# Eight own steps of a memory-attention kernel: token norm, one weight piece and a wait put elsewhere

## The chip, the cores and the metric

The program runs on all 8 cores of one Trainium2 chip, with no traffic between them. Core 2b + part has half of the rows of sequence b (4 sequences of 1024 tokens). The metric is the device time of the slowest core in microseconds, as a median of several executions.

## What is computed

A "Titans" memory attention with 8 heads of 128, then a feed-forward layer whose inputs and weights are quantised to FP4, with a layer norm behind each. Cut to what matters here:

```python
ss = rmsnorm(seq, store_g); keys, values = split(ss @ w_kv)         # chunks of 64 tokens
# per head and chunk: loss = sum(mean((silu(keys @ w0) @ w1 - values)**2) * lr)
surprise = -grad(loss, (w0, w1))
momentum = assoc_scan(mom_gate, surprise); updates = assoc_scan(1 - decay, momentum)
q = rmsnorm(shifted seq, retrieve_g) @ w_q
vals = silu(q @ (w0 + updates[0])) @ (w1 + updates[1])              # weights of q's own chunk
out = (rmsnorm(vals) * (mh_gamma + 1) * gate) @ w_combine
x = layernorm(seq + out)
h = silu(fp4(x) @ fp4(w_gate).T) * (fp4(x) @ fp4(w_up).T)           # fp4: blocks of 16 along the row
x = layernorm(x + fp4(h) @ fp4(w_down).T)
```

## The kernel before

Each engine has its instruction stream written out by hand, and semaphores tie them. The work is cut into 16 steps of one tile of 128 tokens and one group of 4 heads. The first eight (n = 0 to 7, tiles of the other half) only sum gradients. The last eight (n = 8 to 15, r = n - 8, "own steps") keep momentum and updates per chunk, and one step later retrieve with the new weights: r = 0, 1 are the two head groups of own tile 0, and so on. A tail then does the feed-forward layer of four tiles.

TensorE in an own step (loop at L1505): transposes of the activation a1; the next step's hidden product `h1` (L1263); `turn`, transposes of quantised weights or tokens (L1339); `prediction` (L1296); the next step's `keys`; transposes of dp (L1290); `retrieve_x` (L1359), the back product through w1 (L1302), `retrieve_vals` (L1368); `weight_grads` (L1394); `queries` (L1347); transposes of the normalised values; `values`; `combine` (L1382) in three sets of four products, the last of which needs vT_low from VectorE. `h1` waits for the sixth of the eight momentum updates two steps back in its numbering (they read the bank it writes). `keys` and `queries` share the bank b_mix.

VectorE in an own step (loop at L1104): dp (L888); token or weight passes, if the step has any; dh (L1052); the slope for the next step (L833); sum of squares of the retrieved values (L907); then `scan`: momentum (L1019) and updates (L1032) in four parts, with ax (L911), vT_low (L916) and the residual (L925) between them. `ffn_tokens` is a generator, of which `go` takes as many steps as it is told: statistics (L932), aggregate (L935), epsilon (L938), scale (L941, waits for GpSimd's power), then `quantise`: block maximum (L951), two small multiplies (L954, L956; one step), reciprocal (L960), multiply (L963), and behind ScalarE's square three last passes (L967, L970, L975). `quantise_weights` has the steps from the maximum on, seven with eight instructions, for a piece of the weights. `X_AT` puts tile j's tokens at r = 3, 5, 7; the weight pieces are at r = 0, 1, 2, 4. In r = 7 the last three token passes lie in the tail.

GpSimd in an own step: the power for the layer norm (L427, in r = 3, 5, 7, at the front), the power for the retrieved values (L416, L418), the next tile's columns (L400, L402), and four additions W = U + w (L434), each behind two updates. ScalarE: copy of the turned a1 (L677), silu and tanh of h1 (L564, L567), copies of a turn (L597), copy of the keys (L576), copy of the turned dp (L689), squares (L607 for weights, L611 for tokens), the silu of retrieve_x (L621), the square of the values (L625), the copy of the queries (L602).

Of the kernel before, what the change touches and what calls it, by code (L numbers as in the profile page):

```python
# [26 lines left out]
CPT = P // C  # L27
# [18 lines left out]
def titans_attention_then_fp4_ffn(nc, window, own, store_g, retrieve_g, w_kv, w_q, w_step, w_mom, w_decay, w_gate,  # L46
                                  w_combine, mh_gamma, mem_w0, mem_w1, ff_gate, ff_up, ff_down, out):
    ctx = ExitStack()
    with ctx:
# [11 lines left out]
        LAST = STEPS - 1  # L61
# [5 lines left out]
        def group_of(n):  # L67
            return n // PRE if n < N0 else (n - N0) % HG
# [182 lines left out]
        LN_OPS = 2  # L251
# [108 lines left out]
        def _(pool):  # L360
# [61 lines left out]
            def layer_norm_scale():  # L422

                i = norms[0] % 2
                norms[0] += 1
                pool.wait_ge(dve_ve, norms[0])
                nc.gpsimd.tensor_tensor(yrs[i][:, :], yve[i][:, :], neghalf[:, 0:1], ALU.pow).then_inc(pool_ln, 1)  # L427

            def add_w(n, hg, pair):
                for c in range(CPT):  # L430
                    pool.wait_ge(dve_u, 8 * (n - N0) + 4 * pair + 2 * c + 2)
                    h = hg * HPG + 2 * pair
                    u = U_last[:, h:h + 2, :] if c else U_first[:, 2 * pair:2 * pair + 2, :]
                    nc.gpsimd.tensor_tensor(W_v[:, h:h + 2, c, :], u,  # L434
                                            w01[:, None, :].broadcast_to([P, 2, 2 * DH]), ALU.add).then_inc(pool_W, 1)
# [20 lines left out]
            pool.wait_ge(lr_set, 3)  # L456
            for n in range(N0, STEPS):
                hg = group_of(n)
                if n in X_AT:
                    layer_norm_scale()  # L460
                if n > N0:
                    norm_scale(n - 1 - N0)
                if hg == 0 and n + HG <= LAST:
                    load = N0 + (n - N0) // HG + 1
                    pool.wait_ge(pe_v, N0 if load == N0 + 1 else n)
                    load_cur(load)
                add_w(n, hg, 0)
                add_w(n, hg, 1)
            def block_scale(j, s):
                b = slice(FF_HALVES[s][0] // BLK, FF_HALVES[s][1] // BLK)  # L470
                pool.wait_ge(f_hc[j % 2][s], HOPS * (j // 2) + 1)
# [16 lines left out]
        def _(act):  # L488
# [185 lines left out]
            for n in range(N0, STEPS):  # L674
                r = n - N0
                act.wait_ge(pe_a1T, n + 1)
                nc.scalar.activation(turned[:, :], b_T[:, :], ACT.Copy).then_inc(act_a1T, 1)  # L677
                if n == N0:
                    momentum_forward(1)
                if n < LAST:  # L680
                    silu(n + 1)
                if (n, 0) in TURNS:
                    turn((n, 0))
                if n < LAST:
                    keys(n + 1)
                else:
                    queries(r)
                act.wait_ge(pe_dpT, n + 1)
                nc.scalar.activation(turned[:, :], b_T[:, :], ACT.Copy).then_inc(act_dpT, 1)  # L689
                if n in QUANTISED_AT:  # L690
                    square_weights(QUANTISED_AT[n])
                if n < LAST:
                    one_more(n + 1)
                if r >= 1:
                    retrieve_x(r - 1)
                if n in X_AT:
                    square_tokens(X_AT[n])
                if r >= 1:
                    retrieve_sq(r - 1)
                if (n, 1) in TURNS:  # L700
                    turn((n, 1))
                if n < LAST:
                    queries(r)
                if r >= 1:
                    retrieve_vT(r - 1)
# [70 lines left out]
        def _(dve):  # L776
# [327 lines left out]
            for n in range(N0, STEPS):  # L1104
                r = n - N0
                hg = group_of(n)
                output_gradient(n)
                tokens = ffn_tokens(X_AT[n]) if n in X_AT else iter(())
                go(tokens, LN_OPS + 2 + 4)
                if n in QUANTISED_AT:  # L1110
                    go(quantise_weights(QUANTISED_AT[n]))
                if r == 0:
                    dve.wait_ge(act_mid, 4)
                hidden_gradient(n)
                if n < LAST:
                    slope_part(n + 1)
                if r >= 1:
                    retrieve_squares(r - 1)
                scan(n, hg, 0, (0,))
                if r >= 1:  # L1120
                    retrieve_norm(r - 1)
                if n < LAST:
                    go(tokens)
                scan(n, hg, 0, (1,))
                if r >= 1:
                    retrieve_low(r - 1)
                scan(n, hg, 1, (0,))
                if r >= 1:
                    residual(r - 1)
                scan(n, hg, 1, (1,))  # L1130

            def hidden(j, s):
                c0, c1 = FF_HALVES[s]
# [68 lines left out]
        def _(pe):  # L1202
# [302 lines left out]
            for n in range(N0, STEPS):  # L1505
# [3 lines left out]
                    pe.wait_ge(act_vT, r - 1)  # L1509
                    pe.wait_ge(dve_vlow, r - 1)  # L1510
                transpose_heads(a1[n % 2]).then_inc(pe_a1T, 1)
                if n < LAST:
                    h1(n + 1)
                pe.wait_ge(act_a1T, n + 1)
                if (n, 0) in TURNS:
                    turn((n, 0))
                prediction()
                if r >= 2:
                    pe.wait_ge(dve_res, r - 1)
                if n < LAST:  # L1520
# [41 lines left out]
                if n == LAST:  # L1562

                    pe.wait_ge(dve_m, 8 * RLAST + 2)
                    hidden_half(0, 0, 0)
                pe.wait_ge(act_q, r + 1)
                if r == 1:
                    pe.wait_ge(wc_low, H)
                if r >= 1:
# [113 lines left out]
```

## Time and profile before

| | before |
|---|---|
| median of 3 executions | 295.8 us (294.89 to 295.84) |
| profiled execution | 295.73 us |
| its span, slowest core | 293.9 us (core 2; the eight cores 291.2 to 293.9) |
| TensorE busy | 276.0 us (94%) |
| VectorE busy | 229.6 us (78%) |
| ScalarE busy | 127.4 us (43%) |
| GpSimd busy | 108.5 us (37%) |
| chain that ended last | TensorE 67%, VectorE 20%, issue 5% |

The span goes from the first to the last instruction of a core; the rest of the time lies around it. PE is TensorE, PEld its weight loads, DVE VectorE, ACT ScalarE, POOL GpSimd. The chain is followed back from the last instruction, at each step to what released it. The first eight steps take the span up to about 114 us, the own steps from there to about 246 us, the tail the rest.

### The profile page before, as it was taken

Reading aid. Unit: us, or ns where it says so; the run is one execution under the profiler, and the core shown is the slowest. Engines: PE = TensorE matmul, PEld = TensorE weight load, DVE = VectorE, ACT = ScalarE, POOL = GpSimd, SP = SyncE. Lnnn points to the kernel's source line nnn. Section 1 sums busy time; section 2 is a strip of 40 time slices with the busy share of each in tenths; the row PEclk is TensorE's granted clock in tenths of the full one; section 3 lists DMA queues with packets and bytes.
Section 4 is the critical chain, followed back from the end, with each engine's and each line's share of the span. In section 5 each row is a group of like instructions: output and inputs, shape, how many; then the busy total and the mean of one; then the engine's idle time right before and its main releaser. Section 6 shows DMA issues by size and latency. Waiting matters only on the chain.

```text
span 293.9 us, 5438 instructions; the slowest of 8 cores (291.2 to 293.9 us)
## 1 busy us (share of the span) xinstructions
PE 276.0 (94%) x2035; PEld 238.2 (81%) x2035; DVE 229.6 (78%) x518; ACT 127.4 (43%) x322; POOL 108.5 (37%) x135
## 2 busy tenths in 40 slices
PE   7999989999999999989999989999899999897973
PEld 6788878989998999869898988989789877574651
DVE  2557989779668782898889798987939779997583
ACT  3667274675456143334442625334252333533230
POOL 3570945315514201062607344452415445210021
PEclk9999999999999999999999999999999999998987
DMA  5999400000000000000000000000000000000001
GB/s 152 222 312 287 144 0 1 2 0 2 0 2 0 0 3 1 2 0 2 0 2 1 2 0 2 0 0 2 3 0 2 0 3 0 0 3 0 0 18 54
DMA packets 8249, 9.03 MB, mean 31 GB/s; under 512 B 1888, under 2 KB 6688, under 8 KB 8224
## 3 DMA queue, kind: packets, MB, share of 16 engines
q1 hardware_dynamic: 8224, 8.69, 10.3%
q8 instruction: 16, 0.26, 0.4%
q14 instruction: 9, 0.07, 0.1%
HBM read 8.17 MB, written 0.52 MB: 30 GB/s over the span
## 4 chain that ended last, share of the span: by engine, by line
PE 67%; DVE 20%; issue 5%; DMA 2%; ACT 2%; SPq 2%; POOL 1%; POOLq 0%; DVEq 0%
PE bank L1263 17%; PE bank L1326 9%; PE bank L1290 5%; PE bank L1296 4%; PE bank L1302 4%; PE bank L1394 4%; PE bank L1359 4%; PE bank L1347 4%; PE bank L1410 4%; PE bank L1382 3%; PE bank L1368 2%; DMA W<-L_attn_w_kv 2%; PE bank L1588 2%; PE bank L1339 2%; DVE U L1032 2%
## 5 line engine op out<-in xcount | busy, mean ns | idle before, releaser
L434 POOL TENSOR_TENSOR W<-U,w 128x512 f32<-128x512 f32 x32 | 41.2, 1289 | 36.1 <-DVE U L1032 36.1
L1032 DVE SCALAR_TENSOR_TENSOR U<-U,gates,mom 128x256 f32<-128x256 f32 x64 | 31.8, 537 | 0.0
L1019 DVE SCALAR_TENSOR_TENSOR mom<-mom,gates,bank 128x256 f32<-128x256 f32 x64 | 27.6, 473 | 1.5 <-PE bank L1394 1.5
L1263 PE MATMUL bank<-wkv_high,cur_high 128*128 128x512 f32 x64 | 28.1, 438 | 0.8 <-DVE cur_low L815 0.4
L1263 PE MATMUL bank<-wkv_high,cur_low 128*128 128x512 f32 x64 | 25.3, 395 | 0.0
L1263 PE MATMUL bank<-wkv_low,cur_high 128*128 128x512 f32 x64 | 25.2, 394 | 0.0
L416 POOL TENSOR_TENSOR vrs<-vss,neghalf 128x4 f32<-128x4 f32 x8 | 8.3, 1037 | 42.1 <-DVE vss L907 42.1
L1410 PE MATMUL bank<-wgu,raw_gate 128*128 128x320 f32 (+1 forms) x64 | 22.4, 494 | 0.6 <-ACT raw_gate L597 0.6
L400 POOL CAST cur_high<-yT 128x256 fp32r<-128x256 f32 x11 | 6.0, 542 | 40.3 <-PE bank L1263 28.3
L1410 PEld LDWEIGHTS bank<-wgu,raw_gate 128*128 128x128 f32 x64 | 12.2, 202 | 6.9 <-issue 1.7
L1296 PE MATMUL bank<-w,turned 128*128 128x128 f32 x128 | 17.3, 278 | 0.0
L1302 PE MATMUL bank<-w1T,turned 128*128 128x128 f32 x128 | 17.3, 278 | 0.0
L1296 PEld LDWEIGHTS bank<-w,turned 128*128 128x128 f32 x128 | 16.1, 191 | 1.1 <-ACT turned L647 0.3
L1052 DVE SCALAR_TENSOR_TENSOR dh<-dsl,bank 128x512 f32<-128x512 f32 x12 | 8.2, 686 | 11.1 <-PE bank L1302 11.1
L888 DVE TENSOR_TENSOR dp<-bank,lrg 128x512 f32<-128x512 f32 x16 | 11.0, 688 | 7.3 <-PE bank L1296 7.2
L1347 PE MATMUL bank<-yT,wq 128*128 128x128 f32 x128 | 16.3, 280 | 0.0
L602 ACT ACTIVATE qT<-bank 128x512 f32<-128x512 f32 x8 | 4.8, 597 | 26.0 <-PE bank L1347 26.0
L677 ACT ACTIVATE turned<-bank 128x512 f32<-128x512 f32 x8 | 4.8, 598 | 25.8 <-PE bank L1290 25.8
L1302 PEld LDWEIGHTS bank<-w1T,turned 128*128 128x128 f32 x128 | 15.7, 192 | 0.1
L1347 PEld LDWEIGHTS bank<-yT,wq 128*128 128x128 f32 x128 | 14.9, 192 | 0.8
L1359 PEld LDWEIGHTS bank<-qT,W 128*128 128x128 f32 x128 | 15.2, 192 | 0.3 <-issue 0.2
L1359 PE MATMUL bank<-qT,W 128*128 128x64 f32 x128 | 15.3, 271 | 0.0
(200 smaller groups left out, 728.2 us busy)
## 6 DMA issues: line engine op xcount, KB each, us to landing
W<-L_attn_w_kv SPq DMA_DIRECT2D x2, 512.0 KB, 8.4
mom<-L_attn_w_combine SPq DMA_DIRECT2D x1, 1024.0 KB, 14.6
wq<-L_attn_w_q SPq DMA_DIRECT2D x1, 1024.0 KB, 15.9
raw_down<-L_ffn_w_down SPq DMA_DIRECT2D x1, 704.0 KB, 12.6
raw_gate<-L_ffn_w_gate SPq DMA_DIRECT2D x1, 640.0 KB, 8.4
raw_up<-L_ffn_w_up SPq DMA_DIRECT2D x1, 640.0 KB, 8.5
W<-L_attn_w_kv SPq DMA_DIRECT2D x2, 256.0 KB, 3.8
wgu<-window SPq DMA_DIRECT2D x1, 512.0 KB, 6.3
```

Of the source, the lines that this page charges most:

```text
L434: nc.gpsimd.tensor_tensor(W_v[:, h:h + 2, c, :], u, w01[:, None, :].broadcast_to([P, 2, 2 * DH]), ALU.add).then_inc(pool_W, 1)
L1019: nc.vector.scalar_tensor_tensor(out=mom_v[:, h, :], in0=mom_v[:, h, :], scalar=gates_v[:, h, chunk:chunk + 1], in1=dW_bank[pair][c][:, e ...
L1032: nc.vector.scalar_tensor_tensor(out=u_new, in0=u_old, scalar=gates_v[:, H + h, chunk:chunk + 1], in1=mom_v[:, h, :], op0=ALU.mult, op1=AL ...
L1263: ins = mm(dst[:, :], cur_v[load % 2][x][:, k, :], w[y][:, k, c0:c0 + GW], start=(k == 0 and j == 0), stop=(stop and k == KD - 1 and j == ...
L1290: ins = tr(b_T[:, h * DH:(h + 1) * DH], src[:, h * DH:(h + 1) * DH], ident[:, :])
L1296: ins = mm(b_pred[:, hs], turned[:, hs], w01[:, DH:2 * DH], start=False, stop=(h == HPG - 1))
L1302: ins = mm(b_mix[:, hs], turned[:, hs], w1T[:, :], start=True, stop=True)
L1326: ins = mm(sum_bank[s][pair][:, (2 * e + layer) * DH:(2 * e + layer + 1) * DH], left[:, s, hs], right[:, hs], start=(i == 0 and layer == 0 ...
L1347: ins = mm(b_mix[:, h * DH:(h + 1) * DH], wq_v[:, k, c0:c0 + DH], yT_v[:, k, col:col + P], start=(k == 0), stop=(k == KD - 1))
L1359: ins = mm(b_x[:, q], W_v[:, hg * HPG + h, c, 0:DH], qT[hg][:, q], start=True, stop=True)
L1394: ins = mm(dW_bank[pair][c][:, (2 * e + layer) * DH:(2 * e + layer + 1) * DH], left[r, hs], right[r, hs], start=True, stop=True)
L1410: ins = mm(dst[:, 0:c1 - c0], xT[j][:, k, :], wgu[:, k, part * I_FF + c0:part * I_FF + c1], start=(k == 0), stop=(k == KD - 1))
```

## The change

- **VectorE, GpSimd, token norm.** The statistics of a tile's tokens are taken in the step before (r = 2, 4, 6), ahead of the last part of the scan; aggregate and epsilon behind it. GpSimd's power stands in that step between the last two W additions. In r = 3, 5, 7 the scale and all of `quantise` stand between dp and dh (the last three were behind ax, or in the tail). ScalarE's square of the tokens goes ahead of its silu of retrieve_x.
- **First own step.** Its weight piece's first three steps (maximum, small multiplies, reciprocal) go ahead of dp, the others behind it; ScalarE's square goes ahead of the copy of the keys.
- **TensorE.** In r = 1 the next step's `h1` goes behind `prediction`. The wait for the copied queries at the end of r = 0 is dropped, and taken in r = 1 ahead of the next `keys`.

No arithmetic, tile, bank or transfer is changed, and no DMA is moved.

```diff
-            def add_w(n, hg, pair):
-                for c in range(CPT):
+            def add_w(n, hg, pair, chunks=range(CPT)):
+                for c in chunks:
...
             for n in range(N0, STEPS):
                 hg = group_of(n)
-                if n in X_AT:
-                    layer_norm_scale()
                 if n > N0:
                     norm_scale(n - 1 - N0)
...
                 add_w(n, hg, 0)
-                add_w(n, hg, 1)
+                if n + 1 in X_AT:
+                    add_w(n, hg, 1, (0,))
+                    layer_norm_scale()
+                    add_w(n, hg, 1, (1,))
+                else:
+                    add_w(n, hg, 1)
...
+                if r == 0:
+                    square_weights(QUANTISED_AT[n])
                 if n < LAST:
                     keys(n + 1)
...
-                if n in QUANTISED_AT:
+                if r > 0 and n in QUANTISED_AT:
                     square_weights(QUANTISED_AT[n])
                 if n < LAST:
                     one_more(n + 1)
+                if n in X_AT:
+                    square_tokens(X_AT[n])
                 if r >= 1:
                     retrieve_x(r - 1)
-                if n in X_AT:
-                    square_tokens(X_AT[n])
...
+                if r == 0:
+                    piece = quantise_weights(QUANTISED_AT[n])
+                    go(piece, 3)
                 output_gradient(n)
-                tokens = ffn_tokens(X_AT[n]) if n in X_AT else iter(())
-                go(tokens, LN_OPS + 2 + 4)
-                if n in QUANTISED_AT:
+                if n in X_AT:
+                    go(tokens, 1 + 4)
+                    go(tokens)
+                if r == 0:
+                    go(piece)
+                elif n in QUANTISED_AT:
                     go(quantise_weights(QUANTISED_AT[n]))
...
                     retrieve_norm(r - 1)
-                if n < LAST:
-                    go(tokens)
                 scan(n, hg, 0, (1,))
...
                     residual(r - 1)
+                if n + 1 in X_AT:
+                    tokens = ffn_tokens(X_AT[n + 1])
+                    go(tokens, 1)
                 scan(n, hg, 1, (1,))
+                if n + 1 in X_AT:
+                    go(tokens, 2)
...
-                if n < LAST:
+                if n < LAST and r != 1:
                     h1(n + 1)
                 pe.wait_ge(act_a1T, n + 1)
                 if (n, 0) in TURNS:
                     turn((n, 0))
                 prediction()
+                if r == 1:
+                    h1(n + 1)
+                    pe.wait_ge(act_q, r)
...
-                pe.wait_ge(act_q, r + 1)
+                if r >= 1:
+                    pe.wait_ge(act_q, r + 1)
```

## Rows read from the trace of the kernel before

**Rows 1.** Waits of PE, 113 to 135, then 135 to 262 us: total us, times, longest.
```profile
PE bank L1290 <- issue: 0.7, 1, 0.7
PE bank L1394 <- DVE dh L1052: 0.7, 1, 0.7
PE bank L1263 <- issue: 0.4, 1, 0.4
...
PE bank L1382 <- DVE vT_low L916: 1.8, 2, 1.0
PE bank L1290 <- DVE ax L911: 1.2, 2, 0.9
```

**Rows 2.** Timeline, own step 0: start, duration, engine, instruction, idle time before it.
```profile
116.71 0.69 DVE L888 TENSOR_TENSOR dp<-bank,lrg 128x512 f32<-128x512 f32 x1 [1.54 <-PE bank L1296]
...
119.04 0.50 ACT L607 ACTIVATE qm<-qa 128x352 f32<-128x352 f32 x1
...
119.42 1.09 PEld L1302 LDWEIGHTS bank<-w1T,turned 128*128 128x128 f32 x8
...
119.65 1.05 PE L1302 MATMUL bank<-w1T,turned 128*128 128x128 f32 x8
...
121.13 0.68 DVE L1052 SCALAR_TENSOR_TENSOR dh<-dsl,bank 128x512 f32<-128x512 f32 x1
```

**Rows 3.** Timeline, from the end of own step 0 into step 1.
```profile
126.69 0.86 DVE L1019 SCALAR_TENSOR_TENSOR mom<-mom,gates,bank 128x256 f32<-128x256 f32 x2
...
130.30 0.74 ACT L597 ACTIVATE wgu<-bank 128x128 f32<-128x128 f32 x4
```

**Rows 4.** Timeline of POOL, DVE and PE, second half of own step 3.
```profile
171.84 1.27 POOL L434 TENSOR_TENSOR W<-U,w 128x512 f32<-128x512 f32 x1
...
172.46 0.94 DVE L967 SCALAR_TENSOR_TENSOR raw_gate<-qm,raw_gate 128x256 f32<-128x256 f32 x1
...
174.96 0.63 PE L1382 MATMUL bank<-wc_low,vT_high 128*128 128x256 f32 x4
176.55 0.74 PE L1382 MATMUL bank<-wc_high,vT_low 128*128 128x256 f32 x4 [0.96 <-DVE vT_low L916]
```

**Rows 5.** Timeline of DVE, POOL and ACT, from own step 2 into step 3.
```profile
161.93 1.00 DVE L1032 SCALAR_TENSOR_TENSOR U<-U,gates,mom 128x256 f32<-128x256 f32 x2
...
164.83 0.56 POOL L427 TENSOR_TENSOR yrs<-yve,neghalf 128x1 f32<-128x1 f32 x1 [0.54 <-DVE yve L938]
...
165.43 0.41 DVE L941 TENSOR_SCALAR x<-x,ymv,yrs 128x256 f32<-128x256 f32 x1 [0.67 <-POOL yrs L427]
...
166.90 0.42 DVE L963 TENSOR_TENSOR raw_gate<-x,x_inv 128x256 f32<-128x256 f32 x1
...
166.89 0.60 ACT L621 ACTIVATE ax<-bank 128x512 f32<-128x512 f32 x1 [0.57 <-PE bank L1359]
...
167.84 0.69 DVE L1052 SCALAR_TENSOR_TENSOR dh<-dsl,bank 128x512 f32<-128x512 f32 x1 [0.51 <-PE bank L1302]
```

**Rows 6.** Timeline near 29 us: a scalar multiply beside a GpSimd product.
```profile
28.62 1.66 DVE L788 TENSOR_SCALAR wkv_high<-x,sg 128x512 fp32r<-128x512 f32 x2
...
28.79 2.39 POOL L409 TENSOR_TENSOR W<-kk,token_weight 128x512 f32<-128x512 f32 x2 [7.62 <-DVE half_weight L858]
```

**Rows 7.** Timeline of PE, own step 5, between the values and the gradients.
```profile
202.15 0.66 PE L1339 MATMUL bank<-ident,raw_down 128*128 128x128 f32 x4
```

**Rows 8.** Timeline of DVE, ACT and PE at the start of the tail.
```profile
246.50 1.49 DVE L967 SCALAR_TENSOR_TENSOR raw_gate<-qm,raw_gate 128x256 f32<-128x256 f32 x1
...
250.08 1.09 PE L1368 MATMUL bank<-W,ax 128*64 128x128 f32 x16
...
251.38 0.58 ACT L625 ACTIVATE vsq<-bank 128x512 f32<-128x512 f32 x1
```

**Rows 9.** Busy time by stretch, core 2, then core 0; PEclk is third from last.
```profile
268.00:274.00 6.00, 5.42 (x14) 3.11 (x13) 2.63 (x9) 1.78 (x5) 0.29 (x1) 0.72 0.00 0
...
268.00:274.00 6.00, 5.00 (x18) 3.21 (x19) 4.33 (x12) 1.84 (x6) 0.29 (x1) 1.00 0.00 0
```

## Prediction

> **How the profile was read.** First the page: TensorE (PE) is busy 94% of a 293.9 us span, VectorE (DVE) 78%, ScalarE (ACT) 43%, GpSimd (POOL) 37%, and PE has 67% of the chain that ended last. A part of PE's work that starts earlier is therefore worth what it gains, and a part of another engine's only where PE waits for it. So the second view is what PE waited for between 113 us (the first own step) and 262 us [rows 1]: 0.7 us before the first transposes of own step 1 and 0.4 us before its first product ("issue": a semaphore that was the last to come), 0.7 us for dh in own step 0, 1.8 us in two pieces for vT_low, 1.2 us in two pieces for ax. The third view is the timeline of each engine around each of these, to see what is queued where. I number own steps r = 0 to 7; the token work is in r = 3, 5 and 7.
>
> The span is 293.9 us, the execution took 295.73 us, and the median of three is 295.8; so 1.8 us lie outside the span and I take savings in the span one for one. About 0.3% (0.9 us) is what a measurement can tell from no change.
>
> **Own step 0.** In [rows 2] DVE is idle for 1.54 us, from 115.17, before dp starts at 116.71. The passes put in there (three steps, four instructions, between dp's end at 117.40 and the multiply, whose square follows at 119.04) take 1.1 us, so they hide. The multiply follows dp at about 117.32 and ends at 117.85, ACT's square is due at 117.88 instead of 119.04, but now stands ahead of kk and of the transposed dp. ACT's pitch for a square is 0.4 us, for a copy 0.5: kk 118.3, dp's copy 118.8 to 119.4. PE wants that copy at 119.42, where its weight load starts [rows 2]: it just fits, with a bound of 0.1 us lost. The three last passes end at 120.1; dh can start when PE's back product ends at 119.65 + 1.05 = 120.70, not at 121.13 [rows 2]. Worth **0.4 us** to dh and to PE's gradients.
>
> **The seam to own step 1.** The wait for the queries (0.73 us, [rows 1]) goes at r = 0 and appears again in front of the next keys, where it is long over: queries are copied by about 126.2, keys come near 129.6. Queued behind it are keys, dp's transposes and everything of PE; nobody waits. But the hidden product h1 moves behind the prediction. It used to cover ACT's copy of the turned a1 (transposes end, PE goes on with h1). Now PE has nothing between: with everything 0.4 us early, transposes end at 125.97, ACT first copies the queries (125.55 to 126.15), then a1 (to 126.64), so PE's turn starts at 126.68. The 0.4 us wait of h1 was for the sixth momentum update, which ends at 126.69 + 0.86 = 127.55 [rows 3]; behind the prediction that is hidden. Then turn 0.68, prediction 0.89, h1 1.40, keys 1.40 end at 131.05. ACT's copy of the turned weights (0.74 us, [rows 3]) is queued behind both activations of h1, which now end late: h1 ends 129.65, copy from 130.65 to 131.39. PE's transposes of dp wait for it and end at 132.06 instead of 132.71. So of 0.4 + 0.73 + 0.39 us only 0.65 arrive, and dh (DVE is 0.4 us early, not more) leaves **0.6 us**. Bounds: 0.3 if the square in step 0 is late as well, 1.0 if ACT's chain is shorter than I add up.
>
> **Own step 3, what is gained.** In [rows 4] ax is followed by the three last token passes; the first runs beside a GpSimd W addition (171.84 + 1.27 = 173.11) and takes 0.94 instead of 0.42. They hold vT_low, and PE waits 0.96 us: its third set of combine products starts at 176.55 where 0.47 us after the second (174.96) would do, 175.43. That is 1.12 us. Step 5 has the same pattern with the other 0.86 of the 1.8 us [rows 1], 1.0 us counted in this way. With the passes in front of dh both go.
>
> **What is paid for it.** Statistics (0.42, pitch 0.46) go between the last updates of the step before, aggregate and epsilon (0.4) behind them. In [rows 5] the last update ends at 162.93. It starts 0.47 later and then no longer meets the W addition before it, which ends at 162.25, so it takes 0.87 instead of 1.00 and ends at 163.27, and epsilon at 163.56; dp starts at 163.50, not at 163.32. PE's transposes of dp are due at 164.52, dp ends at 164.19: nothing lost (bound 0.15). GpSimd's power is now in front of the last W addition, so that addition waits for epsilon: power 163.64 to 164.20 (0.56 us), W 164.22 to 165.50 (1.28 us, as in [rows 4]). PE needs it for its second pair at 165.8: 0.3 us in hand.
>
> The token scale (0.41 us) waits for the power as well, so it comes 0.02 us after the start of that W addition. Does it run beside it? The nearest row [rows 6]: a VectorE multiply by a scalar column, two of them in 1.66 us beside two GpSimd products of 1.2 us each, where 0.48 each is its shortest; the pass in [rows 4] also ended 0.29 us after the W addition beside it, whatever it needed alone. I take that, and 0.28 us after W: scale until 165.78 instead of 165.84 in [rows 5] (165.43 + 0.41). So the advance is eaten up, and the multiply ends at 167.26, as before (166.90 + 0.42). ACT's square now stands **ahead** of retrieve_x: 167.29 to 167.70, then ax until 168.2 instead of 167.49 [rows 5]; PE is ready for it at 167.73, so it waits 0.45. The passes end at 169.05, dh at 169.69 instead of 168.53, and PE's gradients start at 169.73 instead of 168.87: **0.86 us paid**, 1.12 won, 0.26 left.
>
> Steps 5 and 7 pay less: there PE has a turn of 0.6 us between the values and the gradients [rows 7], which covers dh, and only retrieve_x is late. Step 5: power 196.79 to 197.35, W to 198.65, scale to 198.93, square 200.44 to 200.85, ax at 201.36 where PE wants 201.13: 0.25 paid, 1.02 won, 0.77 left. Step 7: 0.2 paid, nothing won in the step, but its three passes leave the tail.
>
> **Tail.** There the first pass takes 1.49 us beside W, and the three 2.1 us together [rows 8]. Behind them come the first hidden rows and the last retrieval. But that retrieval's square on ACT starts at 251.38, and PE's values end only at 251.17 [rows 8]: **0.2 us**, the rest is bounded by PE. If the slow slot passes to the next operation on DVE even that may be less; if nothing else holds ax, up to 0.9 [rows 1].
>
> **Sum**: 0.6 + 0.26 + 0.77 - 0.2 + 0.2 = 1.6 us; 295.7 - 1.6 = 294.1, and the same from the median.
>
> **Rivals.**
> A. The scale is not held. For it: it takes 0.41 us, about as long as a two-input pass of that size (0.42). Then it ends at 164.65; the maximum reads one tensor; the next small multiply waits for W until 165.5, and the multiply ends at 166.4. ACT's square is done at 166.8, before retrieve_x asks, and dh stays at 167.9. Nothing is paid: 0.6 + 1.1 + 1.0 + 0.2 = 2.9, 292.8 us.
> The Trainium skill, "SBUF — State Buffer", section "Who interferes with whom", says that a VectorE instruction with one SBUF input, outside the two-port modes, does not contend with GpSimd, and that otherwise whoever issues first has the pair for the whole instruction. By the first half of it the scale could run free, by the second the forecast holds; the duration of 0.41 us does not decide between them.
> B. The token chain comes still later. Each us that the scale slips is paid in all three steps. The additions took up to 1.52 us (beside the tail's first pass, which grew with it, [rows 8]), 0.24 more, and the power up to 0.8, 0.25 more: that makes 1.6 - 3 x 0.49 = 0.1 won, 295.6. From a slip of 0.53 us the change loses; with dp late too, 0.85 us gives 296.7. This is the slower side: one mechanism, the GpSimd addition that is now between the power and its user.
> C. The clock. On core 2 the granted clock falls in the tail, after PE's idle time near 267 us, and is 0.72 over 268 to 274 us, while core 0 keeps 1.00 [rows 9]: 6 x 0.28 = 1.7 us is what a fall costs. Core 0's span is 291.6. New idle time in step 3 (0.9 us within 1.5) could bring a fall there, though 0.9 us before did not: 294.1 + 1.7 = 295.8, no change. And should no core fall in the tail, 1 to 2 us come on top.
> D. It does not do what it says in step 0 and 1 (square late, h1 uncovered): 0.6 becomes 0, 294.7.
>
> **Chances.** Forecast 0.45, A 0.25, B 0.12 (half of it slower), C 0.10, D 0.08. The range goes from A to the edge of B and C: 292.6 to 295.7. Faster by over 0.3%: forecast, A, most of D, 0.72; within: 0.21; slower: 0.07.
>
> **What would show it.** Step 0: dh at PE's heels, PE's wait for dh 0.3 instead of 0.7. Step 1: no idle time before a1's transposes, 0.7 before the turn, 0.3 before dp's. Steps 3 and 5: PE's wait for vT_low gone; a token scale of about 1.5 us says forecast, 0.4 says A; PE waiting for ax (ScalarE's) and dh in step 3 likewise. I am wrong if vT_low still holds PE, or if a new wait stands before dp's transposes in steps 3, 5, 7.

## The result, and the profile after

The changed kernel takes 292.7 us (median of 4 executions, 291.61 to 293.51) where the kernel before takes 295.8 (294.89 to 296.87, 4 beside it on the same chip): a ratio of 0.9891 with a 95% interval of 0.9844 to 0.9938. That is 3.1 us less; the prediction had 294.1, 1.7 us less. The direction held and almost half of the size was missing; the time lies at the lower edge of the range of 292.6 to 295.7. Now and then a whole execution is slow (332 to 335 us in three of these series, with some cores of one die at a mean granted clock near 0.81); such executions are left out of the ratios and ranges.

| | before | after |
|---|---|---|
| profiled execution | 295.73 us | 292.92 us |
| span, slowest core | 293.9 (core 2) | 291.1 (core 1) |
| span, all cores | 291.2 to 293.9 | 288.9 to 291.1 |
| TensorE busy | 276.0 (94%) | 273.1 (94%) |
| VectorE busy | 229.6 (78%) | 230.6 (79%) |
| chain: TensorE, VectorE, issue | 67%, 20%, 5% | 70%, 16%, 4% |

From the page of the changed kernel, busy time, and then the chain that ended last:

```profile
PE 273.1 (94%) x2035; PEld 236.5 (81%) x2035; DVE 230.6 (79%) x518; ACT 127.7 (44%) x322; POOL 108.9 (37%) x135
...
PE 70%; DVE 16%; issue 4%; DMA 3%; ACT 3%; POOL 2%; SPq 2%; POOLq 0%; DVEq 0%
```

TensorE has as many instructions as before and loses 2.9 us of busy time, which moving waits hardly explains: some of its products ran faster. That is the first hint that two things happened.

**Where the time went, by landmarks.** The start of each core's own steps shifts from run to run (own step 0's first transposes: 113.68 on core 2 before, 114.41 after, 112.47 to 115.02 on this core in all runs); the shift is there by the first step's transposes already (19.55 and 20.29). Counted from own step 0 the timelines repeat within 0.1 us on all cores up to the first down product. So I read a few landmarks on core 2 in each run: the first product of the weight gradients (L1394, now L1409) in own step r, the first product of the down projection in the tail, and the first of its last twelve products, those of the last tile.

| from own step 0's first transposes, us | r=0 | r=1 | r=2 | r=3 | r=4 | r=5 | r=6 | r=7 | first down | last tile's down |
|---|---|---|---|---|---|---|---|---|---|---|
| before | 8.19 | 22.66 | 38.90 | 55.07 | 72.04 | 89.06 | 106.99 | 123.17 | 149.12 | 171.73 |
| after | 7.87 | 22.43 | 38.68 | 55.62 | 71.32 | 88.41 | 105.21 | 121.41 | 147.22 | 167.47 |
| gained in all | 0.32 | 0.23 | 0.22 | -0.55 | 0.72 | 0.65 | 1.78 | 1.76 | 1.90 | 4.26 |

Up to the first down product the change gave 1.90 us, close to the forecast's 1.6. Another 2.36 us of this core lie between the first down product and the last tile's, where no instruction was moved. There the distance is 20.25 us on core 0 before, on core 0 after and on core 2 after; it is 22.61 on core 2 before, 21.87 on core 1 before and 21.80 on core 1 after. The last twelve products themselves also take longer on core 2 before (before, then after):

```profile
285.41 3.63 PE L1588 MATMUL bank<-wd,raw_up 128*128 128x256 f32 x12 [0.28 <-ACT raw_up L730]
281.88 3.02 PE L1607 MATMUL bank<-wd,raw_up 128*128 128x256 f32 x12
```

Counted to the start of the very last product, the distance is 22.89 us on core 0 in both kernels and on core 2 after, 24.50 on core 1 before, 24.44 on core 1 after and 25.81 on core 2 before, so the clock took 2.9 us from core 2 before. The windows show why. Busy time by stretch, changed kernel, core 1 (the slowest), columns as in [rows 9]:

```profile
262.00:268.00 6.00, 4.36 (x21) 3.02 (x20) 5.54 (x19) 2.14 (x7) 0.53 (x2) 0.93 0.00 0
268.00:274.00 6.00, 6.00 (x17) 3.60 (x16) 2.87 (x8) 1.42 (x4) 0.04 (x1) 0.78 0.00 0
...
280.00:287.00 7.00, 6.09 (x28) 4.05 (x26) 5.67 (x20) 1.50 (x4) 2.00 (x3) 1.00 0.09 31
```

The same of the kernel before, core 2 (its slowest), behind the stretch of [rows 9]:

```profile
274.00:280.00 6.00, 5.08 (x24) 3.50 (x22) 4.85 (x12) 1.66 (x5) 0.33 (x2) 0.95 0.00 0
280.00:287.00 7.00, 6.16 (x24) 4.59 (x25) 6.16 (x21) 2.24 (x8) 1.61 (x4) 0.81 0.06 19
```

Shorter stretches of core 2 before show that these are two different things:

```profile
271.00:272.00 1.00, 1.00 (x3) 0.58 (x2) 0.00 (x0) 0.49 (x1) 0.00 (x0) 0.50 0.00 0
276.00:277.00 1.00, 1.00 (x7) 0.87 (x6) 1.00 (x5) 0.12 (x1) 0.00 (x0) 1.00 0.00 0
282.00:283.00 1.00, 1.00 (x5) 0.86 (x4) 0.80 (x3) 0.47 (x1) 0.00 (x0) 0.81 0.00 0
```

The first is a fall to 0.50, the lower of the clock's two levels (1.2 of 2.4 GHz), from 269.2 to 272.6 us, behind two pauses of TensorE near 267 and 268 us (1.06 and 0.58 us). The second is a steady 0.81, between the levels, from 278 us to the end, with TensorE busy when it began. Before, cores 1, 2, 3, 5 and 6 fell to 0.50 near 269 us and core 7 near 279, and cores 2 and 3 had 0.81 besides. After, core 1 alone fell, once. A fall to 0.50 (21.80 or 21.87 for 20.25) costs 1.6 us, in both kernels; the 0.81 took another 1.3 of core 2's 2.9. The metric is the slowest core, and in both profiles it is a core whose clock was low in the tail. The two slowest cores (2 before, 1 after) differ by 1.92 us up to the first down product, 1.37 from there to the last one (25.81 and 24.44) and 0.2 behind it, less the 0.7 by which the later one started later: 2.8 us, the difference of the spans.

**The waits of PE** of the changed kernel, core 2, 113 to 262 us (total us, times, longest), to be held against [rows 1]:

```profile
PE bank L1354 <- ACT turned L681: 1.4, 2, 0.7
PE bank L1305 <- DVE ax L917: 1.1, 2, 0.8
PE bank L1409 <- DVE dh L1058: 0.8, 2, 0.4
PE bank L1305 <- ACT wgu L601: 0.5, 1, 0.5
PE bank L1607 <- ACT raw_up L736: 0.3, 1, 0.3
PE bank L1383 <- ACT ax L625: 0.2, 1, 0.2
```

vT_low is gone (1.8 us before), as are both waits for "issue". New are turned (0.7 of its 1.4: the turn in step 1, which h1 used to cover), dh in step 3 (0.4), wgu (0.5) and ScalarE's ax in step 3 (0.2). So the long waits were exchanged for several short ones.

**Own step 0.** Changed kernel, timeline, core 2 (columns as in [rows 2]; subtract 0.73 us to compare with it):

```profile
117.34 0.69 DVE L894 TENSOR_TENSOR dp<-bank,lrg 128x512 f32<-128x512 f32 x1 [0.40 <-PE bank L1311]
117.95 0.52 DVE L969 TENSOR_TENSOR qa<-raw_down,qw_inv 128x352 f32<-128x352 f32 x1
118.50 0.50 ACT L611 ACTIVATE qm<-qa 128x352 f32<-128x352 f32 x1 [0.90 <-DVE qa L969]
...
119.38 0.59 ACT L695 ACTIVATE turned<-bank 128x512 f32<-128x512 f32 x1
...
121.53 0.69 DVE L1058 SCALAR_TENSOR_TENSOR dh<-dsl,bank 128x512 f32<-128x512 f32 x1 [0.86 <-PE bank L1317]
```

dh now waits for PE's back product and for nothing else, which is what the prediction wanted to see.

**Step 3, from dp to the gradients.** Changed kernel, timeline, core 2, without the instructions between (subtract 0.51 us to compare with [rows 5]: 0.73 for the start, less the 0.22 gained by then):

```profile
163.96 0.68 DVE L894 TENSOR_TENSOR dp<-bank,lrg 128x512 f32<-128x512 f32 x1
164.12 0.56 POOL L427 TENSOR_TENSOR yrs<-yve,neghalf 128x1 f32<-128x1 f32 x1 [1.35 <-DVE yve L944]
164.64 1.27 POOL L434 TENSOR_TENSOR W<-U,w 128x512 f32<-128x512 f32 x1
164.71 1.35 DVE L947 TENSOR_SCALAR x<-x,ymv,yrs 128x256 f32<-128x256 f32 x1
...
167.58 0.42 ACT L615 ACTIVATE qm<-raw_gate 128x256 f32<-128x256 f32 x1 [0.75 <-DVE raw_gate L969]
167.91 0.58 ACT L625 ACTIVATE ax<-bank 128x512 f32<-128x512 f32 x1
...
168.54 1.09 PE L1383 MATMUL bank<-W,ax 128*64 128x128 f32 x16 [0.23 <-ACT ax L625]
...
169.29 0.68 DVE L1058 SCALAR_TENSOR_TENSOR dh<-dsl,bank 128x512 f32<-128x512 f32 x1
...
170.03 0.49 PE L1409 MATMUL bank<-dh,kk 64*128 64x128 f32 x4 [0.40 <-DVE dh L1058]
```

The scale (0.41 us in [rows 5]) takes 1.35 us here and ends at 166.06, 0.15 behind the W addition that began 0.07 us ahead of it (164.64 + 1.27 = 165.91).

### The profile page after: what moved, and what is told of

It is laid out like the page before. It is cut to its first block, busy times and chain, and to the rows that moved or that the text cites. A ratio compares the mean times of both kernels' runs of the same rounds, so it can differ in the third digit from the quotient of the medians.

```text
span 291.1 us, 5439 instructions; the slowest of 8 cores (288.9 to 291.1 us)
## 1 busy us (share of the span) xinstructions
PE 273.1 (94%) x2035; PEld 236.5 (81%) x2035; DVE 230.6 (79%) x518; ACT 127.7 (44%) x322; POOL 108.9 (37%) x135
## 4 chain that ended last, share of the span: by engine, by line
PE 70%; DVE 16%; issue 4%; DMA 3%; ACT 3%; POOL 2%; SPq 2%; POOLq 0%; DVEq 0%
PE bank L1278 17%; PE bank L1341 9%; PE bank L1425 6%; PE bank L1305 5%; PE bank L1362 5%; PE bank L1409 5%; PE bank L1317 4%; PE bank L1311 4%; PE bank L1374 4%; PE bank L1397 3%; DMA W<-L_attn_w_kv 3%; PE bank L1383 3%; PE bank L1607 2%; PE bank L1354 2%; DVE U L1038 1%
## 5 line engine op out<-in xcount | busy, mean ns | idle before, releaser
L586 ACT ACTIVATE W<-bank,half_weight 128x128 f32<-128x128 f32 x48 | 13.1, 386 | 4.8 <-PE bank L1278 4.8
```

## The experiments

The theory after the result, T: the own steps and the start of the tail give 1.9 us, and the rest is the clock in the tail, which was low on fewer cores, and in one stretch instead of two on the slowest. Its rival, K: the change itself gives the 3 us, and the clock only happens to differ. Below that, three questions on the size of single steps. In every landmark below, 0 is own step 0's first transposes on core 2. The times come from other chips than the first result, where the kernel before took 295.18 us (experiments 1, 2, 3 and 6), 295.46 (4, 5, 7 and 9) or 294.74 (8, 10 and 11), so they are compared by the ratio to it.

**1 and 2. The clock held in both kernels.** Idle transposes of the identity into unused columns of a bank (`keep_clock(spare, n)` makes n of them), in the tail's pauses of TensorE; the same lines in the changed kernel (first label) and in the one before (second).

```diff
             pe.wait_ge(dve_res, RLAST + 1)
+            pe.wait_ge(f_sig[0], OWN - 1)
+            keep_clock(spare, 8)
             turn(("end", OWN - 1))
+            keep_clock(spare, 4)
...
+                if j == 2:
+                    pe.wait_ge(f_sig[0], OWN)
+                    keep_clock(spare, 12)
```

> The changed kernel with 24 transposes of the identity into a free bank, 8 and 4 of them in TensorE's two pauses ahead of the last tile's hidden products (1.06 and 0.58 us) and 12 in the pause ahead of tile 2's down products (1.6 us). Theory T (of the 2.8 us by which the span shrank about 1.9 come from the own steps and about 1 from the granted clock of the tail, which fell on six cores before and on one after): all cores keep the clock at 1.00 in the tail until the last product, the slowest core loses its fall, span 289.8 to 290.5 us, time 291.5 to 292. Rival K (the whole gain is work taken off the path, the clock is an accident of one profile): no difference from the changed kernel beyond 0.5 us, so 292.2 to 293.

> The kernel before with the same 24 transposes. Theory T: the fall near 268 us goes on every core, so that the slowest core gains about 1.7 us (6 x 0.28): 293.5 to 294.3; the distance to the changed kernel with the same transposes is then 1.9 us (1.7 to 2.1). Rival K: 295.3 to 296, distance 3.1.

Measured: changed kernel 291.89 us (291.68 to 293.79), ratio to before 0.9891 (0.9864 to 0.9917); kernel before 293.59 (293.43 to 293.77), ratio 0.9939 (0.9919 to 0.9958). Kernel before with idle transposes, core 2, against [rows 9]:

```profile
268.00:274.00 6.00, 5.76 (x24) 3.72 (x23) 4.35 (x12) 1.96 (x6) 0.63 (x1) 1.00 0.00 0
274.00:280.00 6.00, 5.70 (x34) 4.50 (x33) 4.76 (x13) 2.37 (x7) 0.57 (x2) 1.00 0.00 0
280.00:287.00 7.00, 6.39 (x29) 4.33 (x27) 5.68 (x20) 1.50 (x4) 2.00 (x3) 1.00 0.05 19
```

Every core of it has 1.00 in the four stretches from 262 to 287 us, and from the first to the very last down product all eight cores of both kernels take 22.83 us. What is left between the two is 1.7 us (1.4 by the ratios), and 1.92 by the first down product on this core (149.11 and 147.19). Experiment 1 alone does not tell T from K: its 291.89 us are in T's range, but its ratio of 0.9891 is that of the changed kernel without idle transposes, as K said. Experiment 2 does: T holds, and K, by which 3 us would remain, falls. The clock was worth 1.8 us to the kernel before (0.61%), and between nothing (by the ratio) and 0.8 (by the time) to the changed one. So of the 3.1 us some 1.7 to 1.9 are the change, and the rest, 1.2 to 1.4, is the clock; that rest is a difference, and the 3.1 has itself an interval of 1.8 to 4.6. The profiles' 1.37 agrees with it.

Whether the change makes falls rarer isn't shown: TensorE's longest pause in the tail is 1.5 us before and 1.6 after. In the variants of experiments 5 to 10 without idle transposes one to three cores fell ahead of 274 us; of the two variants that keep the token norm of the kernel before, one core fell in experiment 3 and six in experiment 4. The steady 0.81 stands in the profiles of the kernel before and of experiment 4 alone (two and four cores), and what brings it isn't shown, nor whether it was the idle transposes that kept it away.

**3. The seam alone**: in the kernel before, h1 of step 1 behind the prediction, and the wait for the queries moved.

```diff
-                if n < LAST:
+                if n < LAST and r != 1:
                     h1(n + 1)
...
                 prediction()
+                if r == 1:
+                    h1(n + 1)
+                    pe.wait_ge(act_q, r)
...
-                pe.wait_ge(act_q, r + 1)
+                if r >= 1:
+                    pe.wait_ge(act_q, r + 1)
```

> The kernel before with TensorE's part of the change alone: the hidden product behind the prediction in own step 1, the wait for the queries ahead of the next keys. By the traces of the two kernels: 0.73 us of wait saved and 0.39 us hidden, against 0.74 us that TensorE waits for the copy of a1, 0.22 for a longer turn and 0.49 for the copy of the turned weights; about 0.2 us won or lost at the gradients of step 1 (range -0.3 to +0.2), since VectorE reaches dh no earlier than before. As I predicted it (0.6 for steps 0 and 1 together, 0.4 of it from the piece) it would be 0.2 to 0.3 won.

Measured: 295.02 us (294.14 to 296.02), ratio 0.9993 (0.997 to 1.0015). Step 1's first transposes come at 12.06 instead of 12.96, but its gradients at 22.76 instead of 22.66, and the first down product at 149.17 instead of 149.12. 0.9 us won at the front are lost again within the step, and 0.1 more. The timeline of this variant on core 2, PE's rows, shows both waits:

```profile
125.87 0.90 PE L1339 MATMUL bank<-ident,raw_gate 128*128 128x128 f32 x4 [0.74 <-ACT turned L677]
...
130.97 0.63 PE L1290 MATMUL bank<-ident,dp 128*128 128x128 f32 x4 [0.49 <-ACT wgu L597]
```

0.74 us for the copy of the turned a1, and 0.49 for the copies of the turned weights, which ACT makes behind both activations of the late h1. The -0.1 is inside the -0.3 to +0.2 that was expected.

**4. The weight piece of own step 0 alone**, in the kernel before.

```diff
+                if r == 0:
+                    square_weights(QUANTISED_AT[n])
                 if n < LAST:
                     keys(n + 1)
...
+                if r == 0:
+                    piece = quantise_weights(QUANTISED_AT[n])
+                    go(piece, 3)
                 output_gradient(n)
```

> The kernel before with the first own step's weight piece around dp alone. Counted from step 0's first transposes (core 2, 8.19 us before), the gradients of step 0 start at 7.87; step 1's transposes and h1 start 0.3 us earlier (h1 waits for the sixth momentum update, which comes with dh), so its gradients come 0.3 earlier too: 22.36 against 22.66. Time 0.3 us less than before. Rival: the piece gives nothing, because the seam takes it: then 22.66.

Measured: 295.28 us, before 295.46 beside it, ratio 0.9984 (0.9961 to 1.0007). Gradients of step 0 at 7.86, of step 1 at 22.33, first down product at 148.77: 0.33 to 0.35 us at all three. By the time alone this is not told from nothing; by the landmarks it is 0.33 us that stay. It adds up with the seam: 0.33 - 0.10 = 0.23, which is what both together gave at step 1's gradients.

**5. The token norm alone**: the changed kernel with the parts of 3 and 4 taken back.

> The kernel before with the token norm's part of the change alone. If the parts add up it gives what is left of the changed kernel's 1.90 us at the tail's first down product (149.12 before, 147.22 after) when 0.23 for steps 0 and 1 is taken off: 147.45, 1.67 us won. In it: gradients of step 3 0.78 us late, vT_low's 1.13 us gone in step 3 and 1.0 in step 5, 0.12 in the tail. As I predicted it (0.26 + 0.77 - 0.2 + 0.2) it would be 1.03, at 148.09.

Measured: 293.21 us (292.93 to 293.35), ratio 0.9921 (0.9895 to 0.9947). Gradients at 22.66 in step 1 (before 22.66), 55.86 in step 3, 71.57 in step 4; first down product at 147.44, that is 1.68 us of the 1.90. That is the 147.45 expected if the parts add up. The norm carries nearly all of it.

**6. The scale out of the W addition's way**: in the changed kernel, the power behind both last W additions.

```diff
                 if n + 1 in X_AT:
-                    add_w(n, hg, 1, (0,))
                     layer_norm_scale()
-                    add_w(n, hg, 1, (1,))
-                else:
-                    add_w(n, hg, 1)
```

(with `add_w(n, hg, 1)` ahead of the condition.)

> The changed kernel with GpSimd's power for the layer norm behind the last W addition of the step instead of ahead of it. Theory H (the scale of 1.35 us is held by that addition beside which it starts): the addition now ends before the power, the scale takes 0.41 us and ends about 0.4 us earlier; the wait of TensorE for ax (0.23) goes and that for dh in step 3 shrinks from 0.40 to under 0.1, so 0.5 to 0.65 us off the distance from step 0's first transposes to the tail, time 292.1. Rival L (the scale is slow by itself when it follows the power at once, or reads what GpSimd wrote): it still takes 1.35 us, starts later, and the kernel loses about 1 us.

Measured: 293.3 us (291.97 to 295.44), ratio 0.9936 (0.9909 to 0.9962). Timeline of this variant, core 2:

```profile
162.97 1.29 POOL L434 TENSOR_TENSOR W<-U,w 128x512 f32<-128x512 f32 x1 [1.07 <-DVE U L1035]
...
164.22 0.56 POOL L427 TENSOR_TENSOR yrs<-yve,neghalf 128x1 f32<-128x1 f32 x1
164.81 0.41 DVE L944 TENSOR_SCALAR x<-x,ymv,yrs 128x256 f32<-128x256 f32 x1 [1.04 <-POOL yrs L427]
```

With no addition beside it the scale is back at 0.41 us. That the addition holds it is therefore shown. But it ends at 51.67, and at 51.65 in the changed kernel: the last addition has to wait for the last update, the power for the addition, and the scale starts as late as it used to end. The landmarks stay (first down product 147.25 for 147.22), where 0.5 to 0.65 us had been expected. The effect was right and its worth nil.

**7. h1 of step 1 in front again**, in the changed kernel, with the queries' wait left where the change put it.

```diff
-                if n < LAST and r != 1:
+                if n < LAST:
                     h1(n + 1)
...
                 if r == 1:
-                    h1(n + 1)
                     pe.wait_ge(act_q, r)
```

> The changed kernel with the hidden product of step 1 back in front of the prediction; the wait for the queries stays where the change put it. Theory S (the move of h1 uncovers ScalarE's copies and gives back what the moved wait saves): step 1's transposes start at 11.74 as now, h1 waits for the sixth momentum update until 13.6, but TensorE does not wait before the turn (0.74) nor for the copy of the turned weights (0.49); the gradients of step 1 start at 22.27 against 22.43 now: 0.1 to 0.2 us won. Rival: the move is worth its 0.39 us of hidden wait, and the kernel loses 0.2 to 0.4.

Measured: 293.15 us (292.54 to 293.56), ratio 0.9918 (0.9889 to 0.9948); gradients of step 1 at 22.35 for 22.43, first down product at 147.08 for 147.22. Its waits of PE, core 2, 113 to 262 us:

```profile
PE bank L1278 <- issue: 1.3, 1, 1.3
...
PE bank L1354 <- ACT turned L681: 0.7, 1, 0.7
```

The first line is h1 waiting for the momentum updates of the step before: the 1.1 us that the kernel before waited at two places [rows 1] are now, with 0.2 more, one wait there. So the seam's two moves are each worth nothing by the landmarks: with h1 in front it is the momentum on VectorE that holds step 1, and moving h1 behind the prediction exchanges 1.3 us there for 0.74 and 0.49 at the copies. The gain at step 1 is 0.07 us, under the 0.1 to 0.2 expected; the time doesn't show it, and in this profile three cores fell. Little more could be won there: in either order VectorE goes from its last update to dp without a pause, and dp starts at 16.91 us here, 16.79 in the changed kernel and 17.22 in the kernel before.

**8. ScalarE's square of the tokens behind retrieve_x again**, in the changed kernel.

```diff
-                if n in X_AT:
-                    square_tokens(X_AT[n])
                 if r >= 1:
                     retrieve_x(r - 1)
+                if n in X_AT:
+                    square_tokens(X_AT[n])
```

> The changed kernel with ScalarE's square of the tokens behind its silu of retrieve_x again. The prediction put the wait for ax in step 3 down to the square standing ahead of it. By that, ax (0.58 us) starts when TensorE has retrieve_x, near 0.42 us earlier than in the changed kernel, TensorE waits 0 for it, and the square ends 0.5 us later, with it the three last passes and dh: the wait of 0.2 us for ax goes and the wait for dh grows from 0.40 to 0.7 us. Gradients of step 3 are then 0.1 to 0.4 us later than 55.62, and step 7's the same way up to 0.2. If dh doesn't depend on the square but on the scale alone, gradients come at 55.4.

Measured: 294.36 us (293.54 to 294.70), ratio 0.998 (0.996 to 0.9999). Gradients at 55.93 in step 3 (changed kernel 55.62), 89.12 in step 5 (88.41), 122.57 in step 7 (121.41); first down product 148.34 (147.22). Its waits of PE, core 2, 113 to 262 us:

```profile
PE bank L1409 <- DVE dh L1058: 2.2, 4, 1.0
PE bank L1354 <- ACT turned L681: 1.4, 2, 0.7
```

As expected the wait for ScalarE's ax is gone and the one for dh in step 3 has grown, to 1.00 us where 0.7 was expected:

```profile
168.51 0.41 ACT L615 ACTIVATE qm<-raw_gate 128x256 f32<-128x256 f32 x1
...
170.95 0.49 PE L1409 MATMUL bank<-dh,kk 64*128 64x128 f32 x4 [1.00 <-DVE dh L1058]
```

I had expected 0.1 to 0.4 us in step 3, and it is 0.31. I had missed that steps 5 and 7 pay more (0.40 and 0.46), where I had put up to 0.2 for step 7. In all 1.12 us: without this swap of two ScalarE instructions the change would be worth 0.78 us by the landmarks and 0.2% by the measured time.

**9. Aggregate and epsilon ahead of the last update**, in the changed kernel.

```diff
                     tokens = ffn_tokens(X_AT[n + 1])
-                    go(tokens, 1)
+                    go(tokens, 3)
                 scan(n, hg, 1, (1,))
-                if n + 1 in X_AT:
-                    go(tokens, 2)
```

> The changed kernel with statistics, aggregate and epsilon all ahead of the last part of the scan. GpSimd's power then runs while VectorE does the last updates, the last W addition starts with them done, and the scale, behind dp, meets only the rest of that addition: it ends about 0.75 us earlier (at 50.9 from step 0's transposes, 51.65 now). Theory H (the addition holds the scale until it ends): the wait for ax in step 3 goes, that for dh falls from 0.40 to 0.1 or less, step 3's gradients start at about 55.0 (55.62 now), and the tail's first down product 0.5 to 0.65 us earlier, 146.6 to 146.7. Rival M (the scale costs 1.35 us whatever runs beside it): its end moves no earlier, and nothing is won.

Measured: 291.93 us (291.24 to 292.93), ratio 0.9881 (0.9848 to 0.9915). Timeline of this variant, core 2:

```profile
162.83 0.55 POOL L427 TENSOR_TENSOR yrs<-yve,neghalf 128x1 f32<-128x1 f32 x1
...
164.36 1.28 POOL L434 TENSOR_TENSOR W<-U,w 128x512 f32<-128x512 f32 x1 [0.97 <-DVE U L1038]
164.80 1.00 DVE L947 TENSOR_SCALAR x<-x,ymv,yrs 128x256 f32<-128x256 f32 x1
```

The power now runs while VectorE works on the update, and the last W addition waits for its update alone. Counted from own step 0 it starts 0.40 us earlier than in the changed kernel (49.83 for 50.23) and lets go of the scale as much earlier. Gradients of step 3 come at 55.23 (55.62), the first down product at 146.71: 0.51 us better than the changed kernel, as expected. The steps on the way fell short: the scale ends at 51.27 and not at 50.9, TensorE still waits 0.32 us for dh in step 3 where at most 0.1 was expected, and step 3's gradients were expected at 55.0.

**10 and 11. 7 and 9 together, and the same with the idle transposes of 1.**

> The changed kernel with two edits that were each tried alone: h1 again in front of the prediction in own step 1 (alone: first down product 0.14 us earlier, 147.08 for 147.22 from own step 0's first transposes on core 2), and aggregate and epsilon again in front of the last update (alone 0.51 us earlier, 146.71). If the two act at different places and nothing queues between them, they add: first down product at 146.57, gradients of step 1 at 22.35 (22.43 in the changed kernel), about 292.0 us less what the clock in the tail takes on the slowest core. If one of them used slack that the other needs, it stays near 146.7.

> The same, and 24 idle transposes of TensorE in the tail's three waits, as tried with the changed kernel and with the one before. If the granted clock is all that sets the slowest core apart, every core shows a clock of 1.00 from 262 to 287 us and the time is the 291.9 us of the changed kernel with idle transposes less 0.65 us: 291.2 us, a ratio of 0.9865 to the kernel before. If the idle transposes only help where the clock happened to fall, it is no better than the version without them.

Measured: together 292.07 us (291.56 to 293.31), ratio 0.9912 (0.9886 to 0.9939), gradients of step 1 at 22.34 and first down product at 146.61: the two add, within 0.04 us. The ratio is no better than that of 9; in the profile the clock fell on cores 1, 5 and 7 ahead of 274 us, on one core in that of 9, which may be why. With idle transposes 291.07 us (290.98 to 291.38), ratio 0.9877 (0.9853 to 0.9902), as expected within 0.2 (by the ratio within 0.4, for 0.9865 was expected); here all cores have 1.00 up to 280 us, and three have 0.88 to 0.96 in the last stretch. That is the fastest version, 1.2% below the kernel before; its interval overlaps that of the changed kernel.

## Why the prediction missed the size

| step of the sum | forecast | measured |
|---|---|---|
| steps 0 and 1 | 0.6 | 0.23 |
| step 3, paid up to the gradients | 0.86 | 0.77 |
| step 3, vT_low | 1.12 | 1.27 |
| step 5, paid | 0.25 | 0.07 |
| step 5, vT_low | 1.02 | 1.13 |
| step 7, paid | 0.2 | 0.02 |
| tail up to the first down product | 0.2 | 0.14 |
| sum | 1.6 | 1.90 |
| clock in the tail | 0 | 1.2 to 1.4 (by difference) |

**The clock in the tail** is the step that failed. The prediction saw that core 2 falls and that a fall costs 1.7 us [rows 9] (measured 1.6), and then took savings "in the span one for one" on the slowest core, as if the same falls came again. It gave "should no core fall in the tail, 1 to 2 us come on top" no chance of its own. It also priced only the first of core 2's two losses: the 0.81 from 278 us on took 1.3 us more. The slowest core before had both, as one other core had, where the remaining six had a single fall or none; there was no reason to expect just that again. The number to carry was in the profile: core 0's 291.6 us against core 2's 293.9.

**Steps 0 and 1** were right in step 0 (0.32 of 0.4) and wrong at the seam. The prediction let the advance at the front of step 1 arrive at its end. It foresaw both new waits, for a1's copy (0.7, measured 0.74) and for wgu (0.3, measured 0.49), and took too little time between them: the turn takes 0.90 us where 0.68 was added up (in the kernel before this turn took 0.84, at 129.13; 0.68 is nearer to the other kind of turn in [rows 7]), and wgu's copy came 0.3 us later than added up (17.29 from own step 0 for 16.97). Experiments 3 and 7 say what the seam is worth: -0.1 us.

**Steps 3, 5 and 7** went as predicted, instruction by instruction: dp 0.05 us from its forecast, the power at 163.61 for 163.64 on the clock of the kernel before, no wait at dp's transposes, vT_low gone. The hold of the scale was over-sized: 0.28 us behind W and 1.54 in all, where 0.15 and 1.35 were measured; it began 0.07 us behind W instead of 0.02, and W itself 0.09 earlier. The payments are what is left when TensorE's slack is subtracted from such delays, so 0.23 us less helps to turn 0.25 and 0.2 into 0.07 and 0.02. In step 3 the prediction also started from a wrong row: 168.87 is where ScalarE's square begins, and the gradients begin at 168.75 in the kernel before:

```profile
168.75 0.49 PE L1394 MATMUL bank<-dh,kk 64*128 64x128 f32 x4
```

Its own 169.73 therefore meant 0.98 paid, and 0.77 were measured, 0.21 less, as the scale says; that 0.86 came close to it is partly luck, two errors of opposite sign.

The Trainium skill, "SBUF — State Buffer", section "Who interferes with whom", says that of a VectorE instruction in a two-port mode and a GpSimd one the first to issue keeps the shared ports for its whole instruction, and the trace agrees (the scale takes 1.35 us and ends 0.15 behind W). It also says that a VectorE instruction with at most one input from SBUF, outside the two-port modes, does not contend; whether the scale was in such a mode no run here shows.

**Where dh's delay was put**: the prediction named the square ahead of retrieve_x as a cost (ax late by 0.45 us). Experiment 8 shows that on balance it is a gain: the wait it causes is 0.23 us, and turning it back costs 1.12.

**Rivals.** A (the scale isn't held) gave 292.8, next to the measured time, for the wrong reason: 1.35 us, and 0.41 once the addition is out of the way, refute it. B (the chain slips by 0.5 us) didn't come; the scale was earlier than forecast. C's extra fall in step 3 didn't come: the granted clock is 1.00 on all cores from 114 to 262 us, in both kernels and every variant. D is refuted by experiment 4 for step 0, and comes near the truth for the seam.

**What was to show it.** Step 0: dh at PE's heels, wait 0.40 instead of 0.7 (forecast 0.3). Step 1: 0.74 before the turn, 0.49 before dp's transposes (forecast 0.7 and 0.3). Steps 3 and 5: no vT_low; a scale of 1.35 and 1.37 (forecast 1.5). In the tail the three passes are gone, but the slow slot went to the next operation, as the prediction warned: the first hidden rows (yT x2) take 2.02 us at 245.01 beside the W addition of 1.52. PE's wait for ax there is 0.76 us for 0.9.

## What to carry to other kernels

Work out a saving on an undisturbed core and the clock on the slowest one as a second term, with its own chance: in nine of the ten profiles without idle transposes the slowest of the eight cores is one whose clock was low in the tail (in experiment 3 it is one that merely started late), and how often it falls can differ between two profiles by nearly as much as the change is worth. When a wait is moved off a chain, ask what the next instruction's own producer is (here the momentum behind the queries); if that is as late, the move is worth nothing. And compare two versions by landmarks counted from a common instruction: 0.1 us can be told there, where the times scatter by 2.

## What the hardware showed

- A VectorE scalar multiply of 128x256, 0.41 us alone, takes 1.35 to 1.37 us when it begins 0.07 us behind a GpSimd addition of 1.26 to 1.29, in all of steps 3, 5 and 7; 0.98 to 1.00 when it begins 0.44 behind (experiment 9). It ends 0.15 us behind the addition each time, so it cannot end before the addition does, however early it began. As 0.15 is less than the 0.41 that it takes alone, the rows don't show how much of its work was done beside the addition. A smaller one is held too: the first of 128x22 in step 1 takes 0.33 us, 0.18 alone, beside the addition from 131.35 to 132.63.

```profile
131.35 1.28 POOL L434 TENSOR_TENSOR W<-U,w 128x512 f32<-128x512 f32 x1 [0.76 <-DVE U L1038]
...
132.34 0.33 DVE L960 TENSOR_SCALAR qw_inv<-qw_max 128x22 f32<-128x22 f32 x1
...
132.58 0.17 DVE L962 TENSOR_SCALAR qw_scale<-qw_max 128x22 f32<-128x22 f32 x1
```

- With the same program and pauses of the same length, the granted clock in the tail falls to 0.50 on some cores and not on others, and the cost is 1.6 us (from the first to the very last down product 22.89 or 24.5). 24 idle transposes in three pauses took 1.8 us off the kernel before.
- A third value, 0.81, stood from 278 us to the end on cores 2 and 3 of the kernel before, while cores 0 and 1 of the same die had 1.00: the last twelve down products took 3.63 us on core 2 instead of 3.02.
